# Order of VectorE's instructions in one step of an edge-attention kernel: reciprocal, quotient and last sum close together, head sums and clip behind them

**Profiler page.** The page is one execution under the profiler, slowest core; times in us unless marked ns, Lnnn a source line. Parts: engine busy times, 40 slices in busy tenths (PEclk is TensorE's granted clock), DMA queues, the critical chain, the costliest instruction groups (busy, mean ns, idle before and its releaser), DMA issues.

```text
span 557.4 us, 12498 instructions
## 1 busy us (share of the span) xinstructions
PE 435.3 (78%) x3356; PEld 412.1 (74%) x3356; DVE 487.7 (87%) x1965; ACT 303.0 (54%) x883; POOL 375.4 (67%) x403
## 2 busy tenths in 40 slices
PE   1369887887887887887887888888888878878864
PEld 0368877877877787787787777778778778778854
DVE  6367899999999999999999999999999999999862
ACT  0345556566566565565655655655665565665610
POOL 7777777777777777777777777777777777740000
PEclk9999899999999999999999999999999999999997
DMA  4723745756657557575575565755756657544311
GB/s 102 193 61 95 203 144 149 208 154 172 189 153 200 159 157 200 156 202 159 149 212 151 165 190 157 202 162 148 204 157 184 177 150 206 156 135 129 108 64 43
DMA packets 96583, 87.86 MB, mean 158 GB/s; under 512 B 39676, under 2 KB 90242, under 8 KB 96514
## 3 DMA queue, kind: packets, MB, share of 16 engines
q1 hardware_dynamic: 83106, 67.78, 41.0%
q0 software_dynamic: 12544, 19.29, 14.3%
q10 hardware_dynamic: 864, 0.00, 0.1%
HBM read 58.12 MB, written 28.90 MB: 156 GB/s over the span
## 4 chain that ended last, share of the span: by engine, by line
DVE 56%; PE 20%; issue 13%; ACT 7%; POOL 3%; DMA 1%; SPq 0%
PE ps L407 13%; DVE xw L570 12%; DVE zinv L559 7%; DVE hot L549 6%; DVE stats L472 6%; DVE ssum L529 6%; DVE kqe L524 4%; PE ps L410 4%; DVE clip L536 3%; ACT lnv L312 2%; ACT zeps L349 2%; ACT rst L315 2%; DVE dvar L489 1%; DVE mdif L480 1%; DVE ps L563 1%
## 5 line engine op out<-in xcount | busy, mean ns | idle before, releaser
L407 PE MATMUL ps<-msgs,hot 128*128 128x104 f32 x1164 | 184.9, 282 | 87.6 <-DVE xw L570 87.6
L407 PEld LDWEIGHTS ps<-msgs,hot 128*128 128x128 f32 x1164 | 155.2, 194 | 100.4 <-issue 100.4
L302 POOL DMA_INDIRECT xd<-in_x_dram,idx x196 | 187.4, 956 | 59.8 <-issue 59.8
L302 POOL DMA_INDIRECT xs<-in_x_dram,idx x196 | 186.3, 950 | 60.6 <-issue 58.2
L386 PE MATMUL ps<-w_all,tT 97*128 97x96 f32 (+1 forms) x1176 | 173.0, 298 | 0.7 <-DVE msgs L540 0.5
L386 PEld LDWEIGHTS ps<-w_all,tT 97*128 97x128 f32 x1176 | 163.9, 196 | 8.5 <-issue 6.4
L333 ACT ACTIVATE tT<-ps 96x768 f32<-96x768 f32 x98 | 79.0, 806 | 31.3 <-PE ps L377 25.9
L377 PE MATMUL ps<-ident,hb 128*96 128x128 f32 x392 | 72.6, 281 | 11.8 <-ACT hb L324 11.8
L324 ACT ACTIVATE hb<-xs,nmr,rstd 128x96 f32<-128x96 f32 x196 | 79.7, 455 | 0.8 <-DVE nmr L513 0.8
L324 ACT ACTIVATE hb<-xd,nmr,rstd 128x96 f32<-128x96 f32 x196 | 79.7, 455 | 0.0
L559 DVE RECIPROCAL zinv<-zeps 128x48 f32<-128x48 f32 x98 | 44.4, 453 | 39.7 <-ACT zeps L349 37.6
(11 more groups left out here) (86 smaller groups left out, 368.4 us busy)
## 6 DMA issues: line engine op xcount, KB each, us to landing
xw<-in_x_dram SPq DMA_DIRECT2D x196, 144.0 KB, 2.3
out_dram<-xw SPq DMA_DIRECT2D x196, 144.0 KB
ea<-in_edge_attr_dram SPq DMA_DIRECT2D x27, 336.0 KB
xs<-in_x_dram,idx POOLq DMA_INDIRECT x196
xd<-in_x_dram,idx POOLq DMA_INDIRECT x196
ea<-in_edge_attr_dram SPq DMA_DIRECT2D x1, 288.0 KB
erow<-in_src_dram SPq DMA_DIRECT2D x1, 49.0 KB
erow<-in_dst_dram SPq DMA_DIRECT2D x1, 49.0 KB
```

Source lines behind the costliest of these rows:

```text
L302: nc.gpsimd.indirect_dma_start(into[:, j % RING, k, :], None, x[:, :], bass.IndirectOffsetOnAxis(ap=which, axis=0),).then_inc(gathered[j % ...
L407: last = nc.tensor.matmul(to, hot[:, b, k, s * P:(s + 1) * P], msgs[:, 2 * j + k, :], start=True, stop=not goes_on)
```

**Timings so far.**

| | before |
|---|---|
| median of 3 runs | 559.51 us (559.45 to 561.62) |
| the profiled execution's own time | 559.17 us |
| its span in the profile | 557.4 us |
| VectorE busy | 487.7 us (87%) |
| TensorE busy, matmuls | 435.3 us (78%) |
| GpSimd busy | 375.4 us (67%) |
| ScalarE busy | 303.0 us (54%) |
| mean granted TensorE clock | 0.99 |

**Task.**

```python
h = relu(layernorm(x))
Q, K, V = h @ Wq + bq, h @ Wk + bk, h @ Wv + bv        # by node
E = edge_attr @ We + be                                # by edge
score = exp(clip((K[src] * Q[dst] / sqrt(12) * E).sum(per head), -5, 5))
wV = segment_sum(V[src] * score, dst)
Z  = segment_sum(score, dst)
out = x + wV / (Z + 1e-6)
```

**Patch.** In VectorE's order of one step, `means` moves from behind `newton2` to behind `times_e`, and `finish` from behind `shifts` to ahead of `head_sums`. So `head_sums`, `newton2`, `clips` and `shifts` come after `finish`; `newton0`, `newton1`, `newton2` and `shifts` are issued in every second step only. No instruction is added, removed or resized, and no other engine's program changes.

```diff
                 group(newton0, i + 3)
                 at(z_inverse, i - 2)
                 at(times_e, i)
+                at(means, i - 2)
                 group(newton1, i + 3)
+                at(finish, i - 2)
                 at(head_sums, i)
                 group(newton2, i + 3)
-                at(means, i - 2)
                 at(clips, i)
                 group(shifts, i + 3)
-                at(finish, i - 2)
                 at(lambda j: onehots(j, 0), i)
                 at(lambda j: onehots(j, 1), i)
                 at(lambda j: moments(j, 0), i + 5)
```

**Effect.** The kernel now needs 2.9% less time.

| | before | after |
|---|---|---|
| median | 559.48 us (4 runs) | 543.43 us (543.29 to 544.99, 4 runs) |
| ratio after / before | | 0.9712, 95% interval 0.9682 to 0.9743 |
| span in the profile | 557.4 us | 541.7 us |
| VectorE busy | 487.7 us (87%) | 495.2 us (91%) |
| VectorE idle ahead of the reciprocal, whole span | 39.7 us | 14.3 us |

The account below looks back on a forecast made before the run. The prediction took VectorE to bound the kernel, 487.7 us busy of 557.4, with waits for the denominators in every second step. Recovering 0.48 us a pair less 0.13 us gave net 0.35 us x 49 pairs = 17 us: 542 us, 537 to 551.

Parts of the forecast that it names:

- The loop: Reciprocal, quotient, last sum, TensorE's sums, bias, reciprocal: VectorE's work between reciprocal and last sum lengthens it in steps that wait.
- the shift: Last sum ends 0.37 to 0.45 us earlier, with the head sums (0.27 us) out of the stretch and about 0.1 us more.
- The sum: Per pair of steps: 0.48 us of waits nearly all recovered, about 0.13 us paid back; net 0.35 us x 49 pairs = 17 us.
- What VectorE pays back: The clip, behind the last sum, leaves its shadow and costs 0.05 to 0.1 us a step, about 0.13 us a pair.
- The way to the other side: Clip 0.8 us later; exponential and normalizing activations on ScalarE hold back the bias: about 566 us; chance of slower 0.08.
- The limit behind it: GpSimd's gathers for both edge ends take some 494 us, 5.0 us a step, as much as VectorE would then need.

**Why the prediction was right, and where its reading was off.**

The main cause of the gain is that VectorE no longer waits for the denominators ahead of the reciprocal in every second step, because in the step before that one, the one with normalization, the last sum now starts 0.51 us sooner. The wait took 17.4 us in 33 waits between 100 and 480 us before the change, and no such wait is left there after it; over the whole span VectorE's idle time ahead of the reciprocal fell from 39.7 to 14.3 us, and what is left lies outside that stretch. The kernel went from 559.48 to 543.43 us, ratio 0.9712 (0.9682 to 0.9743); 542 us, within 537 to 551, had been forecast.

**The loop.** The forecast said that reciprocal, quotient, last sum, TensorE's sums and the bias form a loop, and that the instructions between reciprocal and last sum lengthen it. That holds: with the new order only in the steps with a normalization group, the wait is gone and the kernel takes 543.75 us, as with the whole change.

**The step it was read from.** Here the reading was off. The forecast sized the shift on a step without normalization, 0.37 to 0.45 us. But the wait in that step comes from the last sum of the step before it, the one with normalization, since this is what TensorE's next sums wait for. There the last sum moved by 0.51 us (1.86 to 1.35 us behind the reciprocal), which covers nearly the whole wait of 0.54 us. The sum took the whole wait of 0.48 us a pair as recovered, more than the shift that it named could cover; it came out because of the larger shift in a step that it had not read, and in this it was lucky. In the other step the shift of 0.40 us brings nothing, because VectorE reaches the next reciprocal only after its own work: with the new order there alone the kernel took 566.31 us, slower by a ratio of 1.0119 (1.0072 to 1.0166), and VectorE waited for the denominators as often as before, 35 times between 100 and 480 us. Part of that slowdown need not be the order's: in the profiled execution three of the waits, 1.83 to 1.97 us long, lie where TensorE's granted clock fell to the lower of its two levels.

**What VectorE pays back.** About 0.13 us a pair of steps was forecast for the clip, which no longer stands in the gap between quotient and last sum. From reciprocal to one-hot matrices the two steps grew by 0.05 and 0.06 us, 0.11 us a pair. Not in the sum was that the one-hot matrices themselves take longer, 450 ns in the mean instead of 424, 5.0 us over 194 of them; the forecast was 1.4 us too low.

**The balance.** VectorE's idle time ahead of the reciprocal fell by 25.4 us, its busy time rose by 7.5 us (487.7 to 495.2), and new gaps ahead of clip and last sum took 3.4 us while one of 1.7 us ahead of the head sums went. That makes 16.2 us; the spans differ by 15.7 us.

**The way to the other side.** It was that exponential and normalizing activations, later because the clip is later, hold the bias back. The clip did come later: 2.40 us behind the reciprocal in a step without normalization (157.21 to 159.61), against 1.63 us before (306.45 to 308.08). ScalarE does now work without a pause until the bias, but that was ready in time. This is ScalarE's timeline after:

```profile
155.17 0.22 ACT L344 ACTIVATE msgs<-clip 128x16 f32<-128x16 f32 x1 [0.54 <-DVE clip L536]
155.29 0.81 ACT L324 ACTIVATE hb<-xs,nmr,rstd 128x96 f32<-128x96 f32 x2
156.01 0.81 ACT L324 ACTIVATE hb<-xd,nmr,rstd 128x96 f32<-128x96 f32 x2
156.85 0.21 ACT L349 ACTIVATE zeps<-ps 128x48 f32<-128x48 f32 x1
```

The bias ended at 157.06 us, and VectorE came to the reciprocal at 157.21 us: 0.15 us of room. TensorE's sums, for which the bias waits too, ended at 156.81 us and ScalarE's last normalizing activation at 156.82 us, so ScalarE did not hold the bias back here, but only just.

**What sets the pace now.** VectorE's own instructions: the chain that ended last is VectorE's by 80%, and moving the edge product behind the last sum as well, which makes the loop shorter still, took 566.05 us in its one run, because two more instructions must wait for the one just before them: VectorE's busy time rose from 495.2 to 512.9 us. The limit behind it, GpSimd's gathers, was forecast close, and it lies on almost the same spot. VectorE's reciprocals and the gathers for one end of the edges, after the change, from 100 to 480 us (count, duration in ns, first and last start):

```profile
L559 DVE RECIPROCAL zinv<-zeps x76: 434/440/455, 102.4 to 478.0; 128x48 f32<-128x48 f32 x76
...
L302 POOL DMA_INDIRECT xd<-in_x_dram,idx x152: 940/944/1132, 99.6 to 479.5; - x152
```

From these starts VectorE took 10.02 us for two steps, with one reciprocal each, and GpSimd 10.06 us for the four such gathers of two steps; VectorE did not run into the gathers there because GpSimd was ahead, but the lead shrank: VectorE's statistics of a step started 5.2 us behind the end of its last gather at 116 us (110.7 to 115.9) and 3.9 us at 467 us (462.9 to 466.8). With the new order in the normalization steps alone VectorE needed 9.89 us for two steps instead of 10.05 us, and the time stayed at 543.75 us, with VectorE waiting for gathered rows and GpSimd holding 53% of the chain that ended last. That a faster VectorE gains nothing more before the gathers do is shown for this one variant only.

**What to carry to other kernels.**

Where an engine waits in every second step, find the instruction that releases the wait and the step in which that one runs: it is its stretch that must be shortened, and the reordering can be confined to it. Moving an independent instruction out of a loop is worth at most the wait that it shortens, and in this case an instruction that stood in the shadow between two dependent ones cost a slot of 0.05 to 0.06 us elsewhere. Before sizing a gain, divide the busy and issue time of every other engine by the number of steps: here the next limit, 10.06 us for two steps, stood beside a new pace of 10.02 us.

**What was not expected of the hardware.**

One of two one-hot matrices often takes some 0.19 us longer, and this came more often after the change (mean 450 against 424 ns). The two of 155.12 us, and GpSimd's gather issued near it:

```profile
L549 DVE TENSOR_SCALAR hot<-woff,drel x2: 410/504/599, 155.1 to 155.5; 128x384 f32<-128x384 f32 x2
...
154.93 0.95 POOL L302 DMA_INDIRECT xd<-in_x_dram,idx  x1 [0.30 <-issue]
```

Another gather, issued at 149.88 us while the one-hot matrices of 149.65 us ran, took 1.00 us instead of the usual 0.94 us. Of the two of 155.12 us the first, which started 0.19 us behind the gather, took its usual 410 ns, and only the second took 599 ns. The Trainium skill, "SBUF — State Buffer", section on the two separate sides of SBUF, says that VectorE and GpSimd share a pair of ports, and that the one that starts first holds it for its whole instruction while the other blocks, where VectorE's instruction runs in a mode that uses both ports, or reads two inputs from SBUF beside an instruction of GpSimd that reads it. The trace agrees in that one engine's instruction stretches beside the other's, but by 0.06 to 0.19 us, and the first of the two one-hot matrices not at all; a lock for the whole 0.94 us of the gather would have held that one too, so here the measurement decides. No run here shows in which mode the one-hot matrices were made, and none separated the two engines, so the cause stays argued.

The Trainium skill, "VectorE: DVE Perf Modes", section on the DRAIN, reports a chain of copies in which a semaphore after each cost nothing. Here it is different, and the measurement decides: behind the same edge product the next instruction started after 0.22 us where it needed nothing from it, and after 0.39 us where it waited for its result, in the kernel before after 0.33 us (306.82 to 307.15).
